# Issuing the later pieces of the input from ScalarE's queue at the start of the kernel instead of from SyncE behind the small loads

### What is the reference?

```python
def _L0_tok_ref(x, w_dw, b_dw, w_pw, b_pw, gamma, beta):
    h = jnp.transpose(x, (0, 2, 1))
    h = jax.lax.conv_general_dilated(h, w_dw, window_strides=(1,), padding='SAME', dimension_numbers=('NCH', 'OIH', 'NCH'), feature_group_count=d) + b_dw[None, :, None]   # depthwise, 7 taps
    h = jnp.einsum('od,bds->bos', w_pw[:, :, 0], h) + b_pw[None, :, None]
    h = jax.nn.relu(h)
    h = jax.lax.reduce_window(h, -jnp.inf, jax.lax.max, (1, 1, 2), (1, 1, 2), 'VALID')
    h = jnp.transpose(h, (0, 2, 1))
    y = jnp.real(jnp.fft.fft2(h))
    mu = jnp.mean(y, axis=-1, keepdims=True)
    var = jnp.var(y, axis=-1, keepdims=True)
    return (y - mu) * jax.lax.rsqrt(var + EPS) * gamma + beta
...
h = _L0_tok_ref(x, ...)
h = h + _L0_attn_ref(_layernorm(h), ...)   # attention
h = h + _L0_ffn_ref(_layernorm(h), ...)    # attention, MLP and 4 experts
h = h + _L1_attn_ref(_layernorm(h), ...)   # time mixing with a scan
h = h + _L1_ffn_ref(_layernorm(h), ...)    # quantised gated MLP
```

### Which lines change?

ScalarE issues x0b and x1b as its first two instructions, ahead of its wait for the first pieces, instead of SyncE after its 20 or so small loads. The destination tiles, the bytes and the semaphore that they count up (in_x) stay as they are. In SyncE's order the loads behind the two move up by two places.

```diff
@@ sync engine
                 sp.dma_start(natural[64:65, j, 1, 0:128], bias[0:1, :], allow_slow_non_contiguous=True)                    .then_inc(s["in_fold"], 16)
                 sp.dma_start(natural[64:65, j, 1, 128:C], bias[1:2, 0:C1], allow_slow_non_contiguous=True)                    .then_inc(s["in_fold"], 16)
-            load(A["x0"][:, 2:8], "x0b", "in_x")
-            load(A["x1"][:, 2:8], "x1b", "in_x")
             half_spectrum = d["fd"].rearrange("p k (h c) -> p k h c", h=2)[:, :, :, 0:C // 2 + 1]
@@ scalar engine
             a = A
 
+            act.dma_start(A["x0"][:, 2:8], d["x0b"]).then_inc(s["in_x"], 16)
+            act.dma_start(A["x1"][:, 2:8], d["x1b"]).then_inc(s["in_x"], 16)
             act.wait_ge(s["in_x0"], 48)
```

### What does the profiler show before the change?

One profiled execution on the slowest core, in us unless ns is written; L12 is line 12 of the kernel. 1 busy time (PEld: TensorE's weight loads), 2 busy tenths in 40 slices (PEclk: granted clock), 3 DMA queues, 4 the chain that ended last, 5 costly groups with the idle time before them and its releaser, 6 DMA issues. The chain is left out here.

```text
span 703.0 us, 13302 instructions
## 1 busy us (share of the span) xinstructions
PE 627.7 (89%) x4205; PEld 543.6 (77%) x4214; DVE 471.9 (67%) x1200; ACT 386.6 (55%) x1066; POOL 237.2 (34%) x435
## 2 busy tenths in 40 slices
PE   2987889979999989999999999999999999999635
PEld 1766779868777767888999988898789888997422
DVE  6898268667776751333384253766878689968896
ACT  3565534378878883444332235426672667385644
POOL 0398575558788863445200010001100100101101
PEclk9999989989999999999999999999999999999865
DMA  5900112100010001300000000000000000000000
GB/s 173 369 2 0 34 37 43 36 16 15 16 22 14 14 8 29 101 1 0 2 1 1 0 1 1 1 0 1 1 1 0 23 1 2 1 1 24 1 23 22
DMA packets 31327, 18.29 MB, mean 26 GB/s; under 512 B 24683, under 2 KB 29481, under 8 KB 30889
## 3 DMA queue, kind: packets, MB, share of 16 engines
q1 hardware_dynamic: 31272, 17.61, 8.9%
HBM read 16.03 MB, written 1.57 MB: 25 GB/s over the span
## 5 line engine op out<-in xcount | busy, mean ns | idle before, releaser
L587 PE MATMUL PS<-WD,G 128*128 128x192 f32 x960 | 165.2, 328 | 0.0
L587 PE MATMUL PS<-X,WU 128*128 128x512 f32 (+1 forms) x720 | 153.4, 365 | 3.4 <-ACT G L1208 1.4
L587 PEld LDWEIGHTS PS<-WD,G 128*128 128x128 f32 x960 | 155.7, 190 | 0.9
L1208 ACT ACTIVATE G<-PS,cols 128x512 f32<-128x512 f32 (+1 forms) x144 | 88.1, 616 | 113.6 <-PE PS L587 112.0
L587 PEld LDWEIGHTS PS<-X,WU 128*128 128x128 f32 x720 | 120.1, 188 | 27.9 <-ACT G L1208 4.1
L1178 ACT ACTIVATE E<-PS,nmC 128x128 f32<-128x128 f32 x192 | 67.3, 398 | 4.4 <-DVE nmC L1590 4.4
L2176 POOL TENSOR_TENSOR E<-E,rdC 128x512 f32<-128x512 f32 x48 | 49.1, 1040 | 23.7 <-DVE rdC L1603 20.5
L1388 DVE SCALAR_TENSOR_TENSOR cv<-x,cols,cv 128x512 f32<-128x512 f32 x80 | 51.0, 708 | 6.9 <-ACT cv L1056 6.8
L2261 POOL TENSOR_SCALAR rsF<-rsF 128x1 f32<-128x1 f32 x16 | 3.9, 246 | 145.5 <-ACT q2F L1333 145.5
L1178 ACT ACTIVATION_READ_ACCUMULATOR E<-PS,nmC 128x1 f32 x192 | 45.7, 238 | 0.0
L1388 DVE SCALAR_TENSOR_TENSOR H<-PS,comb,H 128x192 f32<-128x192 f32 x64 | 23.8, 408 | 31.9 <-PE PS L587 31.5
(11 more groups left out here) (270 smaller groups left out, 1336.6 us busy)
## 6 DMA issues: line engine op xcount, KB each, us to landing
raw<-in_w_ffn SPq DMA_DIRECT2D x32, 120.0 KB, 2.6
WD<-in_w_ffn SPq DMA_DIRECT2D x1, 2880.0 KB, 15.4
x<-in_x0b SPq DMA_DIRECT2D x1, 1572.0 KB, 6.8
rows<-in_rows SPq DMA_DIRECT2D x1, 1314.0 KB, 9.8
out<-H SPq DMA_DIRECT2D x3, 384.0 KB, 2.6
MIX<-in_w_in SPq DMA_DIRECT2D x1, 1024.0 KB, 5.7
x<-in_x1b SPq DMA_DIRECT2D x1, 786.0 KB, 8.3
x<-in_x0a SPq DMA_DIRECT2D x1, 524.0 KB, 3.8
```

Of the source, the lines that this page charges most:

```text
L587: return nc.tensor.matmul(o, l, r, start=start, stop=stop, **kw)
L1208: act.activation(q["G"][:, m, 0:size * T], up_bank(m)[:, 0:size * T], ACT.Gelu, bias=cols[:, HB + w * HCH + m:HB + w * HCH + m + 1]).then_ ...
```

### What were the times without the change?

| | before |
|---|---|
| median of the runs | 704.56 us |
| the profiled execution | 704.85 us, its span 703.0 us |
| PE, DVE, ACT, POOL busy | 89%, 67%, 55%, 34% of the span |
| the first 17.6 us: PE, DVE, ACT busy | 0.2, 0.6, 0.3 |
| SyncE issues cols, x0a, x1a | at 0.73, 1.18, 1.64 us |
| SyncE issues x0b, x1b | at 12.02, 12.65 us |
| bytes of cols, x0a, x1a | 38, 524, 262 KB |
| bytes of x0b, x1b | 1572, 786 KB |
| granted TensorE clock, whole kernel | 0.959 |

### What was predicted before the run?

VectorE's taps were taken to set the pace where the change acts. A gain of at most 1.3 us against a first-piece delay guessed at 2 to 3 us gave +0.7 us likeliest, 705.3 us, range 702.6 to 708.6.

### Did it help?

The kernel needs nearly the same time, 0.35% more.

The changed kernel takes 707.07 us (median of 16 runs, 706.42 to 708.73) against 704.9 us of the kernel before beside it. The ratio is 1.0035, with a 95% interval of 1.0023 to 1.0047: slower by 2.2 us by the medians and by about 2.5 us by the ratio, within half a per cent, and clear of the measurement's uncertainty. The profiled execution took 707.2 us, its span 705.4 us.

What follows compares the result with a forecast made beforehand.

Steps and rivals of the forecast that it cites:

- strongest way to slower: First loads: large pieces served first, x1a lands near 12, pair 2 begins near 25.8, 708.5 us; slower by over 0.5%: 0.16.
- The step on the gain: Pair 2's first tap waits only for pair 0's pointwise product; VectorE goes on near 20.6, not 21.92: at most 1.3 us.
- The first step that missed: Start of the kernel: 2358 KB competing with 824 KB delay the first pieces by a guessed 2 to 3 us.
- an even sharing of bytes: First loads: both queues share evenly, so the first pieces cost another 824 KB at 407 GB/s, 2.0 us.
- the large loads being served first: First loads: the large pieces take all ahead of the first pieces, which delays these by 5.8 us.
- The sum: Pair 2 begins near 20.0 us plus the delay d, not before 20.6; with d = 2.5 that is 22.5.
- The second step that missed: After pair 2: all later pairs and stages follow by as much as pair 2, 0.6 us with d = 2.5.

### Why was the prediction right in the outcome and wrong in two of its steps?

**The main cause.** The kernel became 2.5 us slower (ratio 1.0035, interval 1.0023 to 1.0047) because 2358 KB issued from ScalarE's queue at 0.73 and 1.17 us pushed back the landing of the first pieces of the input: the first tap started at 11.51 us instead of 6.14. Between 6 and 9 us the DMA engines took packets from the two queues one for one (113 from ScalarE's and 115 from SyncE's, 115 and 114 in a second profile), and ScalarE's carried more: 0.69 MB against 0.46. Shorter stretches were less even (32 and 19 from 5 to 6 us). From 3 to 5 us, while SyncE's queue was moving the column constants in rows of 304 bytes, the difference was extreme in the changed kernel (packets, MB and share of the engines, q10 being ScalarE's queue and q1 SyncE's):

```profile
q10 hardware_dynamic: 63, 0.79, 93.2%
q1 hardware_dynamic: 60, 0.01, 3.1%
```

The Trainium skill, page "DMA: Bandwidth & Descriptors", section "Queues, rings and completion order", says that each DMA engine round-robins between its queue rows at packet granularity; the counts from 6 to 9 us agree, as far as sums over the 16 engines can show it. Three runs carry the cause. With the large loads in SyncE's queue behind the first pieces the first tap started at 5.39 us. With the same bytes on ScalarE's queue in a third of the row length it started at 9.32 us, and the kernel took as long as before (705.22 and 705.22 us); its six issues also ended at 4.3 us instead of 1.6, and that share was not separated. With the loads left alone and only the first tap put off to 12.19 us by dummy work the kernel took 707.35 us, where the changed one took 706.49 us and the one before 703.88 us beside it: the late first tap alone cost no less than the whole change.

**The outcome.** No change over half a per cent was forecast, 705.3 us and slightly slower; 707.07 us was measured, inside the range of 702.6 to 708.6. The place in the range was partly luck: two misses offset each other. What happened at the start is close to what the prediction had named as its strongest way to slower (any loss of over 0.5% had the chance 0.16): the large pieces served first, with pair 2 near 25.8 us and 708.5 us in all; pair 2's taps started at 25.71 us, and less of that delay arrived at the end than the prediction passed on. (Its sum writes +0.7 us as likeliest where its own terms, 22.5 less 21.92, give 0.6; nothing hangs on it.)

**The step on the gain held, but the gain did not come.** With x0b and x1b early, pair 2's first tap was to wait for the pointwise product of pair 0 alone. The trace shows just that wait (24.80 us, released by TensorE), and the wait for x1b is gone. But pair 2 was to gain only if it could start before 21.92 us, and the late first tap took that away. A late first tap removes the wait for x1b by itself: with x1b issued at its old time and the first tap at 12.19 us, pair 2's taps came 13.38 us after the first tap, as in the second profile of the changed kernel.

**The first step that missed: the size of the delay.** The prediction guessed 2 to 3 us for the late landing of the first pieces, nearer to an even sharing of bytes (2.0 us) than to the large loads being served first (5.8 us). It measured 5.37 us. Sharing was even in packets, not in bytes, and with rows of 12.3 KB (1572 KB over 128 partitions) against 4.1 KB and 0.3 KB that comes out close to "large first". The sum then held: pair 2 was to start near 20.0 us plus the delay, which is 25.4, and started at 25.71. Most of that time is VectorE's own work. TensorE added the last part, an idle time of 0.56 us on VectorE: its pointwise product of pair 0 began at 18.90 us, because VectorE's taps were late and not because of the fold of the attention weights, which had ended by 17.61, and it took 5.79 us (4.59 before). In the second profile it took 4.95 us and VectorE did not wait. By the counts of rows the guess could have been nearer (an estimate): the two large loads have 128 rows each, the three small ones too, so with one row in turn the rows of x1a come last of all. The landings fit: x0b at 7.6 us, x0a at 9.8, x1b at 10.9 and x1a at 11.5.

**The second step that missed: the stages behind were to follow by as much.** Pair 2 and the last pair's taps are 3.8 us late, the last maximum only 2.14 us. In these two profiles the rest was given back by TensorE's clock. In the kernel before, TensorE ran at half clock (1.2 GHz) in the last pair, where VectorE has nothing left but to wait for it; in the changed kernel the drop came one pair earlier, while VectorE was still busy with taps. (The kernel before has another drop, from 44 to 50 us, that lies under taps too and delays none of them.) Just before or as it fell, TensorE had waited for ScalarE, 2.21 us in the one and 1.98 us in the other. The last pair of each (first before, then after), and the stretch of half clock in each (the third column from the end is the granted clock):

```profile
69.17 2.97 PE L587 MATMUL PS<-fd,hT 128*128 128x195 f32 x8 [2.21 <-ACT hT L1081]
...
74.16 0.69 DVE L1440 TENSOR_REDUCE hp<-PS 128x256 f32<-128x512 f32 x1 [5.61 <-PE PS L587]
```

```profile
64.62 2.64 PE L585 MATMUL PS<-fd,hT 128*128 128x195 f32 x8 [1.98 <-ACT hT L1081]
...
72.95 1.59 PE L585 MATMUL PS<-fd,hT 128*128 128x195 f32 x8 [0.51 <-ACT hT L1081]
...
76.30 0.69 DVE L1440 TENSOR_REDUCE hp<-PS 128x256 f32<-128x512 f32 x1 [3.97 <-PE PS L585]
```

```profile
70.00:72.00 2.00, 2.00 (x8) 2.00 (x7) 0.00 (x0) 0.32 (x1) 1.84 (x4) 0.50 0.03 8
```

```profile
66.00:68.00 2.00, 2.00 (x6) 1.48 (x6) 2.00 (x4) 1.25 (x5) 1.92 (x3) 0.50 0.00 0
```

VectorE's wait ahead of the last maximum is 3.97 us instead of 5.61, which is the 1.64 us. All eight profiles of the seven kernels fit: from the last pair's taps to its maximum it took 13.47 to 13.57 us in the four whose clock fell in the last pair, and 11.83 to 11.87 us in the other four, the second profile of the changed kernel and that of the kernel whose first tap was put off to 12.19 us among them. The kernel before was profiled once, so how often its last pair is slow is not known, and what moves the drop was not tested. Nor is it shown that this makes the timed runs lose 2.5 us instead of 3.8: the kernel with the first tap put off to 12.19 us had pair 2 3.65 us late and the last pair at full clock, and its runs lost 3.5 us.

**What the diff could not save.** The 1.3 us that the earlier x1b was to give were gained in no run, as the bytes were always moved at somebody's cost. With ScalarE issuing only once the first pieces had landed (at 6.05 us), the first tap was on time at 6.04, but the attention weights that TensorE needs first landed at 17.59 us instead of 13.34, and the kernel took 708.33 us against 705.22. With the large loads behind the first pieces in one queue those weights came at 17.77 us, and the kernel took 706.02 us. Two loads gate pair 2, the first pieces and the attention weights, and every early place of the 2358 KB that was tried delayed at least one of them by over 2 us. The Trainium skill, page "DMA: Bandwidth & Descriptors", section "Issuing engines are not separate DMA queues", says that issuing from several engines saves only the time of issuing, as the loads all run on the same 16 DMA engines. The traces agree for the first pieces: SyncE issued x1a at 1.64 us before and at 1.65 in the changed kernel, and its landing moved from 6.1 us to 11.5.

**What stays open.** From the last maximum to the end of the span the kernels differ by up to 3.9 us in single profiles (625.9 us with ScalarE's loads in a third of the row length, 629.8 with the first tap put off to 10.03 us by dummy work). TensorE's mean clock between 80 and 160 us differed between these two too (0.94 and 0.89), but that alone does not make the difference: the changed kernel, with 0.94 too, needed 629.1 us. The runs of the kernel before lie between 700.4 and 707.1 us, at whole-kernel clocks of 0.957 to 0.969, so a difference of 2 us between single profiles behind the first stage says nothing about the change.

### What carries over to other kernels?

A load on a second queue is not free bandwidth: here it took turns with the first queue, close to packet for packet, so long rows held up the short ones beside them. Before moving a large load forward, list the loads that gate the first work of each engine, and see what it will stand beside or ahead of; cutting the large load into rows no longer than those of the urgent one gave back 2.2 us of the 5.4 here, together with the later issues that it brought. A delay at the start of a stage is not passed on whole either: count what later waits absorb, here 1.6 us at the wait for the second pieces (2.4 in three other profiles). The 1.6 us at the last pair followed from where the clock happened to fall, and are nothing to count on.

### What did the runs show of the hardware that was not expected?

- A row of a load was one packet, whatever its length: ScalarE's queue had 288 packets for two loads and 864 for the same bytes in six, 144 a load, which are its 128 rows and 16 more. With both queues full they took about equal turns: 268 packets against 264 between 6 and 9 us with rows of 4.1 and 2.0 KB on ScalarE's queue, 113 against 115 with 12.3 and 6.1 KB. The rows' lengths are the loads' bytes over 128 partitions.
- A DMA placed in ScalarE's program behind the four activations of the first pair was issued at 6.05 us, when the first of them had started at 6.04 and the last started at 7.86: the queue's issue did not wait for the activations ahead of it.
- With the large loads issued at 6.05 us the last small load of the attention weights landed at 17.59 us instead of 13.34, 5.9 us after its issue at 11.68 instead of 2.0 us after its issue at 11.38: the small loads of one queue can wait for the megabytes of the other.
